# Last expert stage's routing moved into the rotary attention's turns, and the attention stages' layer norm output moved to ScalarE

### What is the reference?

```python
x = x + L0_xattn(layernorm(x), ctx)      # cross attention over 257 keys per sequence
x = x + L0_attn(layernorm(x))            # linear attention, 16 heads
x = x + L0_ffn(layernorm(x))             # 8 experts, top 2
x = x + L1_xattn(layernorm(x), ctx)      # best key gathered, then attention
x = x + L1_attn(layernorm(x))            # rotary, causal softmax attention, 16 heads
x = x + L1_ffn(layernorm(x))             # the stage below

def L1_ffn(x):                           # tokens S = 4096, E = 8, capacity 512
    attn_out = layer_norm(x, nw, nb)
    gates = softmax(attn_out @ wg); idx = argmax(gates)
    mask1 = one_hot(idx); locations = cumsum(mask1, axis=0) - mask1
    mask1 = mask1 * (locations < capacity)
    # each expert takes its first 512 tokens, in token order
    h = gelu(dispatched @ inter_w + inter_b)           # 128 -> 512
    expert_out = h @ output_w + output_b               # 512 -> 128
    moe_out = gate * expert_out[of the token]
    res_mlp_out = gelu(attn_out @ res_inter_w + b) @ res_output_w + b2
    coef = softmax(attn_out @ res_coef)
    return res_mlp_out * coef[:, :1] + moe_out * coef[:, 1:] + x_in
```

### What does the change do?

First part. In the four attention stages ScalarE writes the layer norm output Z as `rstd * x + lessmean`; GpSimd makes `lessmean = -mean * rstd` behind rstd. The experts' stage of layer 0 keeps VectorE's form.

Second part. A class `Routing` holds what was local to the last stage: statistics, the two powers, the normalised rows, their transposes (now kept for all eight groups), logits, one-hot choice, rank, and the sending of rows. Turn g of the rotary attention now does the statistics, normalising and passing of x for group g-1 (g of 1 to 7), and logits, choice, rank and sending for group g-2 (g of 2 to 7). The last stage begins with what is left of groups 6 and 7. Its TensorE items come in another order: residual MLP of groups 0 to 2, the eight experts, then residual MLP of groups 3 to 7, whose result goes through a two-slot buffer and not through one for all groups.

```diff
+        def act_layernorm_output(act, n, source, target, done):
+            act.wait_ge(lessmean_ready, 2 * n + 2)
+            for t in range(TPG):
+                nc.scalar.activation(target(t), source(t), ACT.Identity, bias=lessmean[:, t:t + 1], scale=rstd[:, t:t + 1]
+                                     ).then_inc(done, 1)
...
-        def layernorm_rstd(pool, n, eps):
+        def layernorm_rstd(pool, n, eps, used=None, count=0):
             wait_alone(pool, moments_ready, n + 1)
+            if used is not None:
+                pool.wait_ge(used, count)
             nc.gpsimd.tensor_scalar(variance[:, :], moments[:, :, 1], eps, None, ALU.add).then_inc(variance_ready, 1)
             pool.wait_ge(variance_ready, n + 1)
             nc.gpsimd.tensor_tensor(rstd[:, :], variance[:, :], C("minushalf"), ALU.pow).then_inc(rstd_ready, 1)
+            nc.gpsimd.tensor_scalar(lessmean[:, :], moments[:, :, 0], -1.0, None, ALU.mult).then_inc(lessmean_ready, 1)
+            pool.wait_ge(lessmean_ready, 2 * n + 1)
+            pool.wait_ge(rstd_ready, n + 1)
+            nc.gpsimd.tensor_tensor(lessmean[:, :], lessmean[:, :], rstd[:, :], ALU.mult).then_inc(lessmean_ready, 1)
```

The rotary attention's turn on TensorE and VectorE:

```diff
                             if not is_first(g):
                                 att.pe_y(pe, g, W("b_woT"))
+                            if r >= 0:            # r = g - 2
+                                pe.wait_ge(zT_copied, min(g + 2, GROUPS))
+                                if not more:
+                                    pe.wait_ge(routing.sent_ready, r)
+                                routing.pe_transpose(pe, r)
                             att.pe_logits(pe, g, s, 2)
                             att.pe_transpose(pe, g, 1)
                             pe.wait_ge(VX_ready, VX_DONE * g + VX_DONE)
                             att.pe_values(pe, g, s, 0)
+                            if r >= 0:
+                                routing.pe_gates(pe, r, bank[0])
                             att.pe_logits(pe, g, s, 3)
...
                             att.pe_values(pe, g, s, 2)
+                            if r >= 0:
+                                routing.pe_rank(pe, r, bank[0])
                             att.pe_values(pe, g, s, 3)
...
                             att.dve_weigh(dve, bsteps, g, 2)
+                            if g >= 1:
+                                dve.wait_ge(att.x_done, g)
+                                routing.dve_moments(dve, g - 1)
                             att.dve_normalise(dve, bsteps, g, 0)
                             att.dve_weigh(dve, bsteps, g, 3)
+                            if g >= 1:
+                                routing.dve_normalise(dve, g - 1)
+                            if g >= 2:
+                                routing.dve_choose(dve, g - 2, bank[0])
                             att.dve_normalise(dve, bsteps, g, 1)
                             if ahead:
                                 moments_of_x(g + 2)
+                            if g >= 1:
+                                routing.dve_pass(dve, g - 1)
                             att.dve_normalise(dve, bsteps, g, 2)
-                            if ahead:
-                                normalise_x(g + 2)
+                            if g >= 2:
+                                routing.dve_assign(dve, g - 2, bank[0])
                             att.dve_normalise(dve, bsteps, g, 3)
```

The last stage on TensorE:

```diff
-                        transpose(0)
-                        gates(0)
-                        up(0)
-                        rank(0)
-                        transpose(1)
-                        gates(1)
-                        for j in range(ITEMS):
-                            if j + 1 < ITEMS and j + 1 != GROUPS:
-                                up(j + 1)
...
+                        routing.pe_transpose(pe, GROUPS - 2)
+                        up(0)
+                        routing.pe_gates(pe, GROUPS - 2, bank[1])
+                        up(1)
+                        routing.pe_transpose(pe, GROUPS - 1)
+                        routing.pe_rank(pe, GROUPS - 2, bank[1])
+                        down(0)
+                        routing.pe_gates(pe, GROUPS - 1, bank[1])
+                        up(2)
+                        routing.pe_rank(pe, GROUPS - 1, bank[1])
+                        down(1)
+                        down(2)
+                        transpose_places(0)
+                        transpose_places(1)
+                        up(FIRST)                    # FIRST = 3
+                        for j in range(FIRST, ITEMS):
+                            if j + 1 < ITEMS:
+                                up(j + 1)
+                            if j + 2 < FIRST + E1:
+                                transpose_places(j + 2 - FIRST)
+                            down(j)
```

and on VectorE at its end:

```diff
-                        for g in range(GROUPS):
+                        for g in range(FIRST):
                             add_fetched(g)
+                        for j in range(FIRST + E1, ITEMS):
+                            keep_mlp(j)
+                            add_mlp(j)
+                            add_fetched(item(j)[1])
```

More of the change, by code:

```diff
@@ L162, in wait_alone, with layernorm_moments @@
             eng.nop(nofuse=True)
-        def layernorm_moments(dve, steps, source):
+        def layernorm_moments(dve, steps, source, n=None):
+            if n is not None:
+                dve.wait_ge(moments_ready, n)
             for t in range(TPG):
@@ L205, in build @@
+        routing = Routing(lambda name, shape, dt=F32: sb("f1_" + name, shape, dt), lambda name: sem("f1_" + name))
         attention_buffers = ExitStack()
@@ L686, in turn @@
                             exponential(g, 3)
+                            if ahead:
+                                normalise_x(g + 2)
                             copy_probsT(g, 2)
@@ L1752, in turn @@
                             att.act_exp(act, g, 1)
+                            if g >= 2:
+                                routing.act_copy(act, g - 2)
                             att.act_copy_ST(act, g, 1)
@@ L1927, in rows_of, with item @@
                     return space[at:at + CAP, :].rearrange("(t p) d -> p t d", p=P)
-                def all_rows_sent(eng):
-                    for k in range(slots):
-                        eng.wait_ge(rows_sent[k], 16 * TPG * len(range(k, GROUPS, slots)))
+                FIRST = 3
                 ITEMS = GROUPS + E1
+                def item(j):
+                    if j < FIRST:
+                        return "mlp", j
+                    if j < FIRST + E1:
+                        return "expert", j - FIRST
+                    return "mlp", j - E1
                 with nc.Block() as block:
@@ L2044, in up, with down @@
                                                  start=True, stop=True).then_inc(up_ready[f], 1)
[L2046 removed]
+                        def down(j):
                             k = j % 2
[L2048 removed]
+                            kind, n = item(j)
+                            if kind == "mlp":
                                 w = rw2[:, :, :]
                             else:
[L2051 to L2058 removed]
+                                pe.wait_ge(w2_loaded[n % 2], 16 * (n // 2) + 16)
+                                w = w2[:, n % 2, :, :]
+                            for f in range(4):
+                                pe.wait_ge(gelu_done[f], j + 1)
+                            pe.wait_ge(down_used[k], j // 2)
+                            for t in range(TPG):
                                 for f in range(4):
@@ new lines, in _ @@
+                        routing.act_copy(act, GROUPS - 1)
+                        gelu(2)
+                        act.wait_ge(low_ready, 2)
+                        nc.scalar.activation(prob[:, :, :], prob[:, :, :], ACT.Exp).then_inc(exp_done, 1)
+                        nc.scalar.activation(coef[:, :, :], coef[:, :, :], ACT.Exp).then_inc(exp_done, 1)
+                        copy_places(0)
+                        copy_places(1)
+                        gelu(FIRST)
+                        for j in range(FIRST, ITEMS):
+                            if j + 1 < ITEMS:
+                                gelu(j + 1)
+                            if j + 2 < FIRST + E1:
+                                copy_places(j + 2 - FIRST)
@@ L2157, in pass_x @@
-                        def pass_x(g):
-                            dve.wait_ge(gain_ready, 2 * g + 2)
-                            dve.wait_ge(z2_ready, TPG * g + TPG)
-                            for t in range(TPG):
-                                nc.vector.tensor_scalar(x_tile(g, t), x_tile(g, t), gain[:, t:t + 1], offset[:, t:t + 1],
-                                                        ALU.mult, ALU.subtract).then_inc(x_passed, 1)
-                        def doing(steps):
-                            def do(ins):
-                                steps.did(ins)
-                                steps.settle()
```

(75 more changed lines are left out.)

490 lines of the change are left out of this document (234 added, 256 removed).

### What did one profiled run look like?

The page is one execution under the profiler, slowest core; times in us unless marked ns, Lnnn a source line. Parts: engine busy times, 40 slices in busy tenths (PEclk is TensorE's granted clock), DMA queues, the critical chain, the costliest instruction groups (busy, mean ns, idle before and its releaser), DMA issues. The chain is left out here.

```text
span 1130.3 us, 33315 instructions
## 1 busy us (share of the span) xinstructions
PE 904.7 (80%) x14062; PEld 636.2 (56%) x14062; DVE 596.6 (53%) x2091; ACT 421.4 (37%) x742; POOL 231.4 (20%) x281
## 2 busy tenths in 40 slices
PE   5999857774999999999577877768888859989910
PEld 2555536663677777777155555536665637766610
DVE  3445357775566655653475675547665645531122
ACT  2344334440445445543143343414444423334400
POOL 2114011111111101010231122022111026620055
PEclk9799979998899999999598898969988968989965
DMA  6877811114100000000343440010100010013324
GB/s 255 293 270 275 320 26 44 44 44 119 57 1 1 1 1 1 2 1 1 108 148 86 112 136 22 3 30 14 25 14 23 14 57 29 28 47 111 104 77 90
DMA packets 46435, 85.68 MB, mean 76 GB/s; under 512 B 5576, under 2 KB 27336, under 8 KB 45768
## 3 DMA queue, kind: packets, MB, share of 16 engines
q1 hardware_dynamic: 43216, 77.26, 21.2%
q0 software_dynamic: 3072, 6.30, 2.1%
HBM read 68.07 MB, written 8.65 MB: 68 GB/s over the span
## 5 line engine op out<-in xcount | busy, mean ns | idle before, releaser
L1114 PEld LDWEIGHTS bank<-ew,f_hidden 128*128 128x128 f32 x1024 | 124.1, 192 | 29.7 <-issue 29.7
L193 POOL TENSOR_SCALAR variance<-moments 128x4 f32<-128x4 f32 x48 | 11.0, 228 | 603.8 <-DVE moments L172 603.8
L1172 ACT ACTIVATE f_hidden<-bank,small 128x512 f32<-128x512 f32 x128 | 87.2, 687 | 103.7 <-PE bank L1103 103.0
L1114 PE MATMUL bank<-ew,f_hidden 128*128 128x128 f32 x1024 | 124.3, 275 | 0.0
L1103 PE MATMUL bank<-f_zT,ew 128*128 128x512 f32 x256 | 123.4, 605 | 0.0
L1273 DVE SCALAR_TENSOR_TENSOR X<-bank,f_share,X 128x128 f32<-128x128 f32 x256 | 72.0, 344 | 95.6 <-PE bank L1114 95.6
L357 ACT ACTIVATE S<-S 128x512 f32<-128x512 f32 x64 | 40.4, 631 | 135.8 <-DVE S L342 135.8
L319 PE MATMUL bank<-KX,qT 32*32 32x128 f32 x2048 | 81.4, 303 | 2.5 <-issue 2.4
L319 PEld LDWEIGHTS bank<-KX,qT 32*32 32x32 f32 x2048 | 65.2, 119 | 13.9 <-issue 9.4
L338 DVE TENSOR_REDUCE top<-bank 128x16 f32<-128x512 f32 x64 | 44.2, 691 | 43.6 <-PE bank L319 42.7
L2115 ACT ACTIVATE f_hidden<-bank,small 128x512 f32<-128x512 f32 x64 | 43.9, 687 | 55.6 <-PE bank L2043 54.1
(11 more groups left out here) (210 smaller groups left out, 1706.6 us busy)
## 6 DMA issues: line engine op xcount, KB each, us to landing
keysT<-ctxT_dram SPq DMA_DIRECT2D x64, 514.0 KB, 5.3
c_keysN<-ctxN_dram SPq DMA_DIRECT2D x32, 512.0 KB, 5.6
VX<-V SPq DMA_DIRECT2D x64, 72.0 KB
f_w<-g_w_dram SPq DMA_DIRECT2D x16, 256.0 KB, 3.6
ew<-f_w_dram SPq DMA_DIRECT2D x2, 1024.0 KB, 11.7
QX<-qT SPq DMA_DIRECT2D x32, 64.0 KB
rowspace_dram<-zeros SPq DMA_DIRECT2D x8, 256.0 KB, 2.8
f_places<-rowspace_dram SPq DMA_DIRECT2D x8, 256.0 KB, 3.2
```

The source lines that it names most:

```text
L1114: mm = nc.tensor.matmul(bank[6 + k][:, t * D:(t + 1) * D], hidden[:, e % 4, f, t * P:(t + 1) * P], ew2[:, at:at + D], start=(f == 0), stop ...
L1172: nc.scalar.activation(hidden[:, e % 4, f, :], bank[2 + 2 * (e % 2) + f][:, :], ACT.Gelu, bias=W("f_b1")[:, 2 * e + f:2 * e + f + 1]).then ...
```

### What were the times without the change?

| what | before |
|---|---|
| median of 3 runs (lowest to highest) | 1127.55 us (1127.27 to 1137.07) |
| profiled execution: its own time, its span | 1132.13 us, 1130.3 us |
| TensorE matmul busy | 904.7 us (80%) |
| VectorE busy | 596.6 us (53%) |
| ScalarE busy | 421.4 us (37%) |
| GpSimd busy | 231.4 us (20%) |
| mean granted TensorE clock | 0.896 of full |

### What was predicted before the run?

TensorE was taken to bound the kernel, waiting for softmax steps in rotary turns and saturated, then idle during gathers, in the last stage. 1127.5 - 62 + 25 - 3 = 1087.5 us; predicted 1087 us, range 1066 to 1110.

### Faster or slower?

New time over old: 1.0408, so slower.

The changed kernel takes 1175.17 us (median of 4 runs, 1169.5 to 1179.06) against 1127.41 us (median of 4 runs, 1122.74 to 1137.07): ratio 1.0408, 95% interval 1.0328 to 1.0489. It is 4% slower. The profiled execution of the changed kernel took 1179.06 us with a span of 1177.3 us.

The account below looks back on a forecast made before the run.

Parts of the forecast that it names:

- frees VectorE but lengthens GpSimd's chain: net 3 us gained: Three attention stages other than rotary: layer norm output on ScalarE frees VectorE, lengthens GpSimd's chain; net 3 us gained.
- The strongest counter-case: Rotary turns wait for every added VectorE step (56 us); ScalarE's blocking waits cost 4 us in each of three stages: about 1134 us.
- plus 25 us, 3.5 us a turn: Seven rotary turns: added statistics, normalising, passing and, in six, routing were charged 3.5 us a turn, 25 us in all.
- VectorE's pieces that TensorE waits for between softmax steps: Rotary turns: VectorE's added work, about 7 us a turn, sits between weigh and normalise, which TensorE waits for.
- its own added matmuls: Rotary turns: the routing moved there gives TensorE about 3 us of added work a turn.
- 62 us less: Last stage: first expert 66 us earlier, less 4 us for an up matmul set; net 62 us earlier.
- The first expert's up matmul: Last stage, starting at about 912: first expert at 952 us where it had started at about 1018, 66 us earlier.
- the set of up matmuls that the forecast named: Last stage: one MLP up matmul set goes ahead of the last expert's down matmuls, adding 4 us.
- the five MLP items behind the experts: Last stage: five residual MLP items, 38 us, come after the experts and hide in GpSimd's 50 us of gathering.

### Why was the prediction wrong?

The forecast was 1087 us, 40 us faster; measured were 1175.2 us, 48 us slower.

**The main cause** is ScalarE's layer norm output. The prediction gave it a gain of 3 us in three stages (it frees VectorE) and nothing of its own in the rotary stage. With it alone, on the kernel before, the kernel took 1198.6 us, 6.1% slower. Without it, the rest of the change took 1107.5 us, 2.0% faster. So it costs 68 us in the changed kernel. The step that failed is "frees VectorE but lengthens GpSimd's chain: net 3 us gained": it weighed the two engines that had been in the layer norm and not what stands behind the passes in ScalarE's stream. In cross attention 0 the four passes (1.64 us) stand ahead of two copies of transposed probabilities that TensorE waits for. TensorE then waits 1.38 us a turn, and within 2.4 us of each of these waits its clock is at half. With the output alone on ScalarE the stage took 168.7 us at a mean clock of 0.83. With the same passes two copies later it took 137.0 us at 1.00, where the kernel before took 141.6 us at 0.92. With all outputs moved to the end of ScalarE's turns the changed kernel took 1128.9 us, so the place alone costs 46 of the 68 us.

The other 21 us stay open in part. ScalarE takes 0.48 us a tile where VectorE took 0.35, `lessmean` comes behind rstd on GpSimd, and ScalarE makes Z and the spread keys one after the other where two engines had made them side by side. In the rotary stage 8.9 us of it are idle time of TensorE ahead of the transposes of Z. No run separates the three.

On the clock, the Trainium skill, page "TensorE: Matmul & The Clock Gate", section "HAM oscillation — how this bites in real kernels", tells of a kernel whose recurring waits throttle TensorE again on every tile. The trace agrees in kind: the clock was low behind each of the six waits of 1.38 us. The waits of that page are for transfers, longer than the work between them; those here are for ScalarE and far shorter than a turn.

The page "ScalarE: Activation LUTs" of the Trainium skill, section "Table sets: the hidden batching unit", says that identity is in every table set, so that it brings no reload beside exp. The traces agree: 20 table loads before and 20 after. Reloads are not the cause.

**The strongest counter-case** in the forecast was 1134 us: every added VectorE step waited for in the rotary turns (56 us) and 4 us lost in each of three stages to ScalarE's blocking waits. It named the right place, ScalarE's blocking waits, and mis-sized them: the three stages lost 24.5, 4.0 and 17.7 us. Of the 24.5 us in cross attention 0, 13.4 are idle time of TensorE and 11.1 are the same 1344 matmuls at a clock of 0.85 for 0.92, for which the forecast had no term.

**The rotary stage.** Forecast plus 25 us, 3.5 us a turn, on the reading that a turn is about 25 us long with 4 us of TensorE idle. Four middle turns of the kernel before take 80.9 us, 20.2 each, with 2.6 us idle. With the routing alone the stage took 30 us more, 5.0 us in a middle turn. The size was somewhat low. The mechanism, VectorE's pieces that TensorE waits for between softmax steps, is only part of it: TensorE's idle time grew by 0.9 us a turn, its own added matmuls take some 2.3 us (the forecast had about 3), and about 1.8 us come from the clock, 0.83 for 0.89. The last two are estimates from busy time times granted clock. VectorE's added busy time, 5.1 us a turn, is about equal to the whole, which proves nothing. Together with ScalarE's output the stage lost 51 us.

**The last stage.** Forecast 62 us less, measured 51 us less. The first expert's up matmul was forecast 40 us after the last addition of the rotary stage and came after 38.8 us (1048.6 less 1009.8). But the forecast put it at about 1018 us in the kernel before, where the trace has 1011.3, so that the gain up to there is 60.8 us and not 66. The eight experts then take 77.3 us for 67.9, 9.4 us more where 4 were forecast: 3.4 us are the set of up matmuls that the forecast named, and the rest is that TensorE now transposes the next places ahead of the down matmuls, which puts the load of the places on the chain. A swap of those two gave 5.6 us back. From the last result to the end it is 51.5 us for 51.1, so the five MLP items behind the experts do hide in the gathers, as forecast.

**The sum** by measured parts: -51 for the last stage, +30 for the routing in the rotary stage and +68 for ScalarE's output give +47 us; the two traces differ by 47.0 us of span, the medians by 47.8. The first two are from traces; the kernel with the routing alone was 22 us faster than the kernel before by the medians, which fits their -21. The 68 us are a difference of medians.

### What carries over to other kernels?

When work moves to an engine with more idle time, ask what stands behind it in that engine's in-order stream and who waits for that. A share of 37% busy says nothing about it. The same four passes made a stage of 141.6 us one of 168.7 or of 137.0 us, according to two places in one turn. A short wait of TensorE that comes back every turn is to be priced with the clock that it may cost, not with its own length. When two busy times grow by the same amount as the span, that is no proof of a cause: add up the idle and busy time of the engine that sets the pace, at its clock. And a change in two halves should be timed in halves: here one was 2% faster and hid behind the other.

### What did the runs show of the hardware that was not expected?

One more wait of TensorE of 1.38 us in each of six turns brought the granted clock of cross attention 0 from 1.00 to a mean of 0.83, though no wait in these turns was longer. It was low within 2.4 us behind each of the six, and so it was in the changed kernel. Waits of 0.76 us, one a turn, stand in all these kernels; without the six longer ones the stage had 1.00 in one kernel, 0.93 in another and 0.92 in the kernel before. A single wait of 1.46 us in the first of these was not followed by a lower clock. At half clock the same sixteen matmuls take 1.08 us for 0.64. The stage lost 32 us where the six waits sum to 8; 26 of the 32 us are busy time of TensorE.

A ScalarE pass over 128x128 in float32 with a bias and a scale for each partition took 482 ns in the mean, VectorE's pass with two operands for each partition 352 ns.
